# Rotary attention in even and odd halves on four row strips, and causal selection after the exponential in self-attention

**Trace summary.** The page is one execution under the profiler, slowest core; times in us unless marked ns, Lnnn a source line. Parts: engine busy times, 40 slices in busy tenths (PEclk is TensorE's granted clock), DMA queues, the critical chain, the costliest instruction groups (busy, mean ns, idle before and its releaser), DMA issues. The chain is left out here.

```text
span 1947.5 us, 44516 instructions
## 1 busy us (share of the span) xinstructions
PE 1595.1 (82%) x15468; PEld 1269.0 (65%) x15468; DVE 1160.1 (60%) x2717; ACT 908.4 (47%) x2675; POOL 753.3 (39%) x1108
## 2 busy tenths in 40 slices
PE   1899998759999980095899999999999568874998
PEld 0576666636666650095788788888887456654998
DVE  5444543633444438965766766767776457666677
ACT  1455544624444430152466656556656546653332
POOL 3633320053233206423555555555555465523000
PEclk9999999869999995598999999999999779995999
DMA  4322220043323205300000000000000045420000
GB/s 108 101 84 84 75 76 12 6 117 86 101 82 98 86 3 179 108 1 1 1 1 2 0 0 0 0 0 0 0 0 1 25 132 141 133 71 1 12 16 16
DMA packets 80636, 95.52 MB, mean 49 GB/s; under 512 B 12030, under 2 KB 71646, under 8 KB 75112
## 3 DMA queue, kind: packets, MB, share of 16 engines
q1 hardware_dynamic: 79048, 88.58, 16.0%
q10 hardware_dynamic: 1440, 4.98, 0.7%
HBM read 71.07 MB, written 21.00 MB: 47 GB/s over the span
## 5 line engine op out<-in xcount | busy, mean ns | idle before, releaser
L641 DVE TENSOR_REDUCE cross_negmax<-cross_scoreA 128x4 f32<-128x512 f32 x256 | 175.9, 689 | 240.9 <-PE cross_scoreA L703 238.9
L1202 POOL TENSOR_TENSOR rot_kz<-rot_cosp,rot_sinp 64x256 f32<-64x256 f32 x256 | 195.7, 764 | 256.4 <-DVE rot_sinp L1295 246.8
L538 ACT ACTIVATE cross_expT<-cross_scoreB 128x512 f32<-128x512 f32 x256 | 151.8, 598 | 177.7 <-PE cross_scoreB L703 177.1
L1243 ACT ACTIVATE rot_probs<-rot_score,rot_negmax 128x128 f32<-128x128 f32 x512 | 181.3, 368 | 52.0 <-DVE rot_negmax L1303 51.6
L641 DVE TENSOR_REDUCE self_negmax<-self_scoreA 128x4 f32<-128x512 f32 x128 | 87.3, 684 | 140.4 <-PE self_scoreA L703 140.4
L1235 ACT COPY rot_pT<-rot_turn 128x512 f32<-128x512 f32 x128 | 75.2, 588 | 184.2 <-PE rot_turn L1380 182.7
L1212 POOL TENSOR_TENSOR rot_probs<-rot_probs,rot_inv 128x512 f32<-128x512 f32 x128 | 133.2, 1041 | 28.5 <-DVE rot_inv L1318 17.6
L1295 DVE SCALAR_TENSOR_TENSOR rot_cosp<-rot_q,v_L_attn_bq,v_rope_cos 128x256 f32<-128x256 f32 x128 | 61.8, 483 | 134.5 <-PE rot_k L898 130.8
L1371 PE MATMUL rot_score<-rot_kz,rot_qT 128*128 128x256 f32 x512 | 132.3, 381 | 0.0
L703 PE MATMUL cross_scoreA<-cross_ks,cross_qs 125*128 125x128 bf16 x1024 | 104.1, 226 | 21.7 <-DMA cross_ks<-mask_scratch 20.5
L703 PEld LDWEIGHTS cross_scoreA<-cross_ks,cross_qs 125*128 125x128 bf16 x1024 | 66.6, 101 | 67.6 <-issue 47.5
(11 more groups left out here) (313 smaller groups left out, 4677.6 us busy)
## 6 DMA issues: line engine op xcount, KB each, us to landing
stack_scratch<-cross_part SPq DMA_DIRECT2D x32, 384.0 KB, 5.0
cross_qs<-stack_scratch SPq DMA_DIRECT2D x64, 192.0 KB
cross_ks<-stack_scratch SPq DMA_DIRECT2D x64, 192.0 KB
stack_scratch<-self_part SPq DMA_DIRECT2D x16, 384.0 KB, 4.6
self_qs<-stack_scratch SPq DMA_DIRECT2D x32, 192.0 KB
self_ks<-stack_scratch SPq DMA_DIRECT2D x32, 192.0 KB
bf_w_up<-in_L_ffn_up_weights SPq DMA_DIRECT2D x9, 512.0 KB, 4.0
bf_w_down<-in_L_ffn_down_weights ACTq DMA_DIRECT2D x9, 512.0 KB, 4.2
```

The source lines that it names most:

```text
L538: act.activation(expT[:, j % 4, :], scoreB[j % 2][:], ACT.Exp).then_inc(exp_done, 1)
L641: dve.tensor_reduce(to, scoreA[u % 2][:].rearrange("p (h k) -> p h k", h=G), AX.X, ALU.max, negate=True).then_inc(max_done, 1)
L1202: pool.tensor_tensor(kz[r, q, k, :, i, :], cosp[r, k % 2, 1, :].rearrange("p (b t) -> p b t", b=2), sinp[r, k % 2, 1, :].rearrange("p (b t ...
L1243: act.activation(probs[:, k % 4, i * S:(i + 1) * S], scoreb[k % 2][:, i * S:(i + 1) * S], ACT.Exp, bias=negmax[:, k % 4, i:i + 1], accum_o ...
```

**Old kernel.**

| | us |
|---|---|
| median time of three runs | 1955.13 |
| time of the profiled execution | 1949.28 |
| span of its profile | 1947.5 |
| span's busy time: TensorE / VectorE / ScalarE / GpSimd | 1595.1 / 1160.1 / 908.4 / 753.3 |
| rotary stage, 1000 to 1400 us: score units read by VectorE | 84 |
| the same, 1100 to 1200 us: TensorE / VectorE / ScalarE / GpSimd busy | 96.8 / 70.8 / 59.3 / 55.9 |
| self-attention, 100 to 260 us: score units read by VectorE | 75 |
| the same, 100 to 200 us: TensorE / VectorE / ScalarE / GpSimd busy | 96.3 / 50.5 / 51.7 / 37.0 |

**Task.**

```python
# 1: self-attention, 16 heads of 8; V is 512 wide, so 32 a head
Q = split(x); K = split(x @ Wk + bk); V = split(x @ Wv + bv)
scores = einsum('bhqd,bhkd->bhqk', Q, K) + where(tril, 0, -inf)
x + gelu(softmax(scores) @ V) @ Wf + bf
# 2: cross-attention, 3: butterfly feed-forward
# 4: rotary attention, 16 heads of 64
q = split(x @ wq.T + bq); k = split(x @ wk.T + bk); v = split(x @ wv.T + bv)
rotate(t) = stack([-t[..., 1::2], t[..., ::2]], -1).reshape(t.shape)
q = q * cos + rotate(q) * sin; k = k * cos + rotate(k) * sin   # cos, sin by position and place
scores = where(triu(k=1), -inf, einsum('bhqd,bhkd->bhqk', q, k))
(softmax(scores / 8) @ v) @ wo.T + bo
# 5: cross-attention, 6: mixture of experts
```

**Patch.** In the rotary stage the rows of `wq` and `wk` are ordered so that the 128 rows of one product hold the even dimensions of four heads, 32 rows each, and those of another the odd ones. The swapped weights go; VectorE multiplies both halves by cosine and by sine, and GpSimd adds one to the other with the halves exchanged. The bias of q and k enters as one bf16 matmul ahead of each product, from three bf16 parts; that of v goes through `woT` once and is added to `x`. The scores of four heads are made side by side: each head lies in 32 rows (a strip) of the array and has its PSUM bank, even and odd halves are added in PSUM, and a group of 16 heads of one sequence is issued at once. The row sums of the exponentials move from ScalarE to a reduction on VectorE. The loop over pairs is unrolled, q and k share one PSUM bank in turn.

In self-attention scores B have no mask matmul; GpSimd puts zero for the later tokens into the exponentials, and the product with V waits for that.

```diff
+            def keep_past(n, j):
+
+                pool.wait_ge(exp_done, 8 * n + j + 1)
+                seen = expT[:, j % 4, :].rearrange("p (h q) -> p h q", h=G)
+                pool.affine_select(out=seen, in_=seen, compare_op=ALU.is_ge, fill=0.0, base=0,
+                                   pattern=[[0, G], [1, S]], channel_multiplier=-1).then_inc(kept, 1)
...
+                alone = kind == "cross1" or (own and ready is b_ready)
                 for i in range(G):
                     h = head(g, i)
                     mm = pe.matmul(out[:, i * S:(i + 1) * S], stationary[0:rows, n % LANES, h, b * S:(b + 1) * S],
                                    moving[0:rows, n % LANES, h, b * S:(b + 1) * S],
-                                   start=(kind == "cross1"), stop=(kind == "cross1" or i == G - 1))
+                                   start=alone, stop=(alone or i == G - 1))
...
-                mask_product(scoreB[j % 2], n, j // 4, True)
+                if masked:
+                    mask_product(scoreB[j % 2], n, j // 4, True)
...
-        queries = ["L1_attn_bq", "L1_attn_bq_swapped"]
-        split = ["wqT", "wqT_swapped", "wkT", "wkT_swapped", "wvT"]
-        others = ["L1_attn_bk", "L1_attn_bk_swapped", "L1_attn_bv", "woT"]
+        con_loaded, late_loaded = sem("con_loaded"), sem("late_loaded")
+        split = ["wqT", "wkT", "wvT"]
...
+            pe.wait_ge(value_loaded, 16 * 2)
+            pe.wait_ge(copied, 2)
+            for j in range(J1):
+                mm = pe.matmul(bias_bank[0:1, S:2 * S], value_bias[:, j:j + 1], v["woT"][:, j, :], start=(j == 0), stop=(j == J1 - 1))
+            mm.then_inc(turned, 1)
+            pe.wait_ge(row_copied, 1)
+            pe.wait_ge(bias_zero, 2)
+            pe.matmul(bank[:, 0:D], wide_ones[:], row_bias[:], start=True, stop=True).then_inc(turned, 1)
...
+                        pool.wait_ge(mixed, 2 * i + 2)
+                        if u == 0 and has(n - 2):
+                            for strip in range(STRIPS):
+                                pool.wait_ge(a_ready[strip], 2 * (n - 1))
+                        pool.tensor_tensor(qk[:, n % 2, u % 2, u // 2], turns[:, i % 2, 0], turns[:, i % 2, 1, ::-1, :],
+                                           ALU.add).then_inc(rotated, 1)
...
+            def weights_of(un):
+                act.wait_ge(max_done, un + 1)
+                if un >= RING:
+                    act.wait_ge(turned, un - RING + 1)
+                strip = un % STRIPS
+                for g in range(NG):
+                    e = act.activation(probs[:, un % RING, g * S:(g + 1) * S], scoreb[strip][:, g * S:(g + 1) * S],
+                                       ACT.Exp, bias=negmax[:, un % 8, g:g + 1])
+                e.then_inc(exp_done, 1)
...
-                                           ACT.Exp, bias=negmax[:, k % 4, i:i + 1],
-                                           accum_out=sums[:, k % 4, i:i + 1]).then_inc(exp_done, 1)
...
+                dve.tensor_reduce(sums[:, at:at + 2, :], probs[:, at:at + 2, :].rearrange("p u (h k) -> p u h k", h=NG),
+                                  AX.X, ALU.add).then_inc(sum_done, 1)
+                dve.wait_ge(sum_done, d + 1)
+                dve.reciprocal(inv[:, at:at + 2, :], sums[:, at:at + 2, :]).then_inc(inv_done, 1)
...
-                        for s, bk, bias in ((0, qb, "L1_attn_bq"), (1, kb, "L1_attn_bk")):
-                            for dst, o, name, table in ((cosp, 0, bias, "rope_cos"), (sinp, W2, bias + "_swapped", "rope_sin")):
-                                dve.scalar_tensor_tensor(
-                                    dst[:, k % 2, s, :].rearrange("p (b t) -> p b t", b=2),
-                                    bk[:, o:o + W2].rearrange("p (b t) -> p b t", b=2), v[name][:, k:k + 1],
-                                    v[table][:].unsqueeze(1).to_broadcast([P, 2, S]), ALU.add, ALU.mult).then_inc(mixed, 1)
...
+                        of = projb[:].rearrange("p (h b t) -> p h b t", h=2, b=2)
+                        for k, table in enumerate(("rope_cos", "rope_sin")):
+                            dve.tensor_tensor(turns[:, i % 2, k].rearrange("p h (b t) -> p h b t", b=2), of,
+                                              v[table][:].unsqueeze(2).to_broadcast([P, 2, 2, S]), ALU.mult).then_inc(mixed, 1)
...
+            def scores(n, b):
+                first = 8 * n + 4 * b
+                if b == 0:
+                    pe.wait_ge(rotated, 8 * (n + 1))
+                if first:
+                    pe.wait_ge(exp_done, first)
+                for out in scoreb:
+                    pe.matmul(out[:].rearrange("p (h k) -> p h k", h=NG), identb[:],
+                              v["causal"][:].unsqueeze(1).to_broadcast([P, NG, S]), start=True, stop=False)
+                at = slice(b * S, (b + 1) * S)
+                for g in range(NG):
+                    for half in range(2):
+                        for strip in range(STRIPS):
+                            rows = slice(32 * strip, 32 * strip + 32)
+                            mm = pe.matmul(scoreb[strip][:, g * S:(g + 1) * S], qk[rows, n % 2, 0, g, half, at],
+                                           qk[rows, n % 2, 1, g, half, at], start=False, stop=(g == NG - 1 and half == 1))
+                            if g == NG - 1 and half == 1:
+                                mm.then_inc(a_ready[strip], 1)
+
+            def project(n, u):
+                i = 8 * n + u
+                if u == 0:
+                    pe.wait_ge(hT_ready, n + 1)
+                if i:
+                    pe.wait_ge(mixed, 2 * i)
+                w, of = v["wqT" if u % 2 == 0 else "wkT"], [hT[:, n % 2, k, :] for k in range(2)]
+                for half in range(2):
+                    out, j = projb[:, half * W2:(half + 1) * W2], u // 2 * 2 + half
+                    pe.matmul(out, v["qk_bias"][:, 8 * (u % 2) + j, :], v["ones_bf"][:], start=True, stop=False)
+                    mm = split_product(pe, out, [w[:, k, j, :] for k in range(2)], of, start=False)
+                mm.then_inc(projected, 1)
...
+            def weigh(un):
+                n, b, strip = un // 8, un // 4 % 2, un % STRIPS
+                pe.wait_ge(pT_ready, un + 1)
+                if un % 8 == 0:
+                    pe.wait_ge(v_ready, 4 * (n + 1))
+                if un % 2 == 0 and un:
+                    pe.wait_ge(o_ready, un // 2)
+                for g in range(NG):
+                    h = NG * g + strip
+                    col = ((strip % 2) * 2 + g // 2) * S
+                    mm = pe.matmul(outb[64 * (g % 2):64 * (g % 2) + 64, col:col + S], vals[:, n % 3, b, h * HD1:(h + 1) * HD1],
+                                   pT[:, un % 2, g * S:(g + 1) * S], start=True, stop=True)
+                mm.then_inc(pv_done, 1)
...
-                        for bk, w in ((qb, "wqT"), (kb, "wkT")):
-                            turned_x = [hT[:, q, i, :] for i in range(2)]
-                            split_product(pe, bk[:, 0:W2], [v[w][:, i, k, :] for i in range(2)], turned_x)
-                            mm = split_product(pe, bk[:, W2:2 * W2], [v[w + "_swapped"][:, i, k, :] for i in range(2)], turned_x)
-                        mm.then_inc(projected, 1)
...
-                        out = scoreb[k % 2]
-                        pe.matmul(out[:].rearrange("p (h k) -> p h k", h=G), identb[:],
-                                  v["causal"][:].unsqueeze(1).to_broadcast([P, G, S]), start=True, stop=False)
-                        for i in range(2):
-                            j = 2 * g + i
-                            mm = pe.matmul(out[:, i * W2:(i + 1) * W2], qT[:, p, j, b * S:(b + 1) * S],
-                                           kz[:, p, j, b, :, :].rearrange("p h t -> p (h t)"), start=False, stop=(i == 1))
-                        mm.then_inc(a_ready, 1)
...
+            for t in range(STEPS):
+                for u in range(8):
+                    un = unit(t, u, 4)
+                    if exists(un):
+                        turn(un)
+                    un = unit(t, u, 5)
+                    if exists(un):
+                        weigh(un)
+                    if u % 4 == 0 and has(t - 2):
+                        scores(t - 2, u // 4)
+                    if has(t - 1):
+                        project(t - 1, u)
+                        if u in (0, 1, 3, 4):
+                            values(t - 1, (0, 1, 3, 4).index(u))
+                    if u == 2 and has(t - 3):
+                        out_projection(t - 3, 0)
+                    if u == 5 and has(t):
+                        mix("x", 0, t)
                         pe.wait_ge(ln_done, 2 * (t + 1))
                         for b in range(2):
-                            mm = pe.transpose(mixb[:, b * S:(b + 1) * S], xn[:, p, b, :], ident[:])
+                            mm = pe.transpose(mixb[:, b * S:(b + 1) * S], xn[:, t % 2, b, :], ident[:])
                         mm.then_inc(xT_ready, 1)
```

(69 more changed lines are left out.)

428 lines of the change are left out of this document (188 added, 240 removed).

**Forecast.** The prediction took TensorE to bound the rotary stage and self-attention: 1955 - 97 (rotary) - 24 (self-attention) + 2 (preparation) + 10 (coupling and ramps) = 1846 us, with 1810 to 1900 us in 8 cases of 10.

**After the run.** Slower: a run takes 26.5% more time than it did.

| | before | after |
|---|---|---|
| median time, us (4 runs each) | 1954.74 | 2473.6 |
| ratio, with 95% interval | | 1.2648 (1.2626 to 1.267) |
| span of the profile, us | 1947.5 | 2472.3 |
| first and last scores of self-attention, us | 53.4 / 316.9 | 53.2 / 304.6 |
| first matmul of the feed-forward stage, us | 829.7 | 818.0 |

The kernel became 519 us slower. Self-attention ends 12 us earlier, and the stages between it and the rotary stage keep that lead, so that all of the loss, and more, lies in the rotary stage: from first to last matmul it takes some 1170 us in place of 630. A pair of sequences takes 72 us, averaged from the first to the last of the 32 score groups (1117 us are 15.5 pairs). Counted in the same way, the kernel before takes 36.8 (584.8 us for 127 of 128 units); the 38.1 of the prediction are the middle of its stage.

What follows compares the result with a forecast made beforehand.

Steps and rivals of the forecast that it cites:

- the 38.1 of the prediction: Rotary stage before the change: time of a pair in us, from 84 units in 400 us at 4.76 us a unit.
- TensorE bounds the rotary stage: Rotary stage: TensorE, busy 96.8 of 100 us, sets the time; what shortens its chain shortens the stage.
- 31 us for TensorE and 26 us for VectorE: Rotary stage: work per pair after the change; TensorE falls to 31 us, VectorE stays near 26 and comes second.
- gave back 1 us a pair for a shared bank: Rotary stage: q and k share a bank, so 1 us is returned, making 32 us a pair.
- 10 us in all for coupling: Whole kernel: coupling and ramps that the forecaster couldn't see add 10 us.
- The way to slower that I named: Rotary scores: 128-column weight loads come one after another, 3 us more a pair, kernel near 1990 us; slower had chance 0.11.
- the 1.75 us that I had used: Rotary scores of one sequence: small float32 matmuls side by side in row strips; 3.5 us a pair.
- Self-attention: Self-attention stage: a mask matmul of 0.22 us goes in each of 128 units, 28 us; 24 us counted.
- as estimated (0.6): Self-attention: GpSimd gains about 0.6 us a unit and has room.
- Preparing biases and weights: Preparation of biases and weights: adds about 2 us.
- 97 us less 10 for coupling: Rotary stage saves 16 x 6 = 97 us; coupling and ramps take back 10 us.

**Why the prediction was wrong.**

I forecast 1846 us, 109 us less than before; measured were 2473.6 us, 519 us more.

**The main cause** is a ring of waits through TensorE, VectorE and GpSimd, in every second slot through ScalarE too. It is made by the order in which each engine takes its work inside a slot. The projection of slot u waits for the transposes and the product with V that stand ahead of it on TensorE; these transposes wait for GpSimd's scaling in slot u-1; that scaling stands behind GpSimd's addition of the rotated halves in slot u-1, which needs VectorE's multiplications and so the projection of slot u-1. Every slot so costs the sum of these steps, 9 us on average, and a pair 72 us, where the kernel before takes 37. In every second slot ScalarE's copy of the output bank (the PSUM bank of the product with V) adds to it: it is queued behind the copy of the fresh transposes, in some slots behind exponentials too. With only GpSimd's two blocks exchanged, the scaling ahead of the addition, the kernel took 2073.8 us, with the output copy moved to the head of ScalarE's slot as well 1960.5 us: 513 of the 519 us, with not one instruction fewer. With a third order changed, VectorE's subtraction for the low part of the turned x ahead of its multiplications, it took 1889.3 us. A useless addition of 1.22 us in each slot on GpSimd, which is idle for three quarters of the stage, cost 186 us.

**The step that failed** was "TensorE bounds the rotary stage", carried over from the kernel before to the kernel after. I summed the work of each engine for a pair, 31 us for TensorE and 26 us for VectorE, took the larger one and gave back 1 us a pair for a shared bank. The sum of TensorE was right: with the three orders changed, its busy time over the stage is 493 us, 31 us a pair, and it was 596 us before. VectorE's is 376 us, 23.5 a pair. But a sum of work is only a lower bound. What a pair takes is the larger of that and the longest ring of waits, and I never walked one. The 1 us that I gave back for the bank that q and k share covers only the direct wait, and that is small: with the three orders changed, the weight loads of the projections wait 2.3 us in 200 for the multiplications. I also allowed 10 us in all for coupling that I couldn't see; it was several hundred.

**Why the kernel before had no such ring** can be read from its trace and source; it was not tested apart. There, too, GpSimd writes k ahead of scaling, and the path from the projection over VectorE (1.7 us), GpSimd's two writes (1.6 us) and its scaling (1.04 us) to the transposes is no shorter. Here it is in the timeline of the kernel before, and the wait for the scaling in 400 us of the stage (1000 to 1400 us: total, times, longest):

```profile
1107.39 0.36 PE L896 MATMUL rot_q<-rot_hT,v_wqT 128*128 128x256 f32 x1
...
1109.17 0.48 DVE L1295 SCALAR_TENSOR_TENSOR rot_cosp<-rot_q,v_L_attn_bq,v_rope_cos 128x256 f32<-128x256 f32 x1 [0.99 <-PE rot_k L898]
...
1110.91 1.61 POOL L1202 TENSOR_TENSOR rot_kz<-rot_cosp,rot_sinp 64x256 f32<-64x256 f32 x2 [2.81 <-DVE rot_sinp L1295]
...
1112.60 1.04 POOL L1212 TENSOR_TENSOR rot_probs<-rot_probs,rot_inv 128x512 f32<-128x512 f32 x1
...
1113.71 0.64 PE L1380 MATMUL rot_turn<-v_ident,rot_probs 128*128 128x128 f32 x4
```

```profile
PEld rot_turn L1380 <- POOL rot_probs L1212: 8.1, 26, 0.5
```

From the start of a projection to the transposes that need its slot's scaling are 6.3 us. But the projection stands at the head of TensorE's slot, and the transposes behind it and the scores, so that these are the transposes of the next slot, with a further projection between. The ring has two slots to close, 9.5 us, and in 400 us of the stage TensorE's weight loads wait 8.1 us for the scaling. The change puts the transposes at the head and leaves one slot, and in a kernel where TensorE's slot is some 4 us of work, the path, 5.3 us from the start of a projection to the start of the transposes, doesn't fit.

**The clock** multiplied the loss. I had no term for it. While TensorE waits in every slot its granted clock is 0.74 on average, and the same 5472 records keep it busy 698 us in place of 493 us. With nothing changed in TensorE's instructions the clock over the stage rises to 0.92 with two of the orders changed and to 0.96 with all three, so it is a consequence, and up to 204 us of the loss are matmuls of the ring at the lower of the two levels. How much of it would remain at the whole clock no run here can show. The Trainium skill, page TensorE: Matmul & The Clock Gate, section "What's actually happening", puts it that "the default state is throttled, and activity releases the throttle"; by that rule, the trace agrees: TensorE stands idle from 1257.1 to 1260.8 us, its granted clock is 0.50 from 1261.0 to 1264.4 us, while it works without a pause, and 1.00 from there on, through the scores of a sequence.

**The way to slower that I named** did not happen. I feared that weight loads of 128 columns make the strips run one behind another, 6.9 us for the scores of a sequence; the trace has 1.99 us at the whole clock, 14% over the 1.75 us that I had used. The kernel did become slower, but by another mechanism, and the price that I gave, near 1990 us, is off by 480 us.

**Self-attention** went the forecast way, with 60% of the size. I counted 24 us of the 28 us that 128 mask matmuls of 0.22 us take; with this part alone the kernel took 1937.7 us where the kernel before took 1952.1, 14.4 us less. The select operation costs 0.64 us, as estimated (0.6), but products with V now also wait for it.

**Preparing biases and weights** was priced at 2 us and cost nothing that can be seen: the feed-forward stage begins 11.7 us earlier with the whole change, and 12.2 us earlier with the self-attention part alone. From there to the first matmul of the rotary stage are 68.3 us with the whole change and 74.6 before it, 6 us less, which the prediction had not counted; what saves them was not tested.

**What the change is worth** with the order put right: 1889.3 us, 48 us less than with the self-attention part alone. I had forecast 97 us less 10 for coupling. A pair takes 35.0 us where I had forecast 32, and TensorE works 31 of them; what is left is waits, from 1200 to 1400 us 22.2 us for the copy of the output bank and 7.4 us of the scores for the rotated halves.

**What to carry to other kernels.**

Before summing the work of a software pipeline, walk its rings: take one instruction, follow what it waits for back over all engines, and count both the "is ready" waits and the instructions that merely stand ahead in each engine's own order, until you are back at the same instruction some slots earlier; the time of the path divided by the slots that it spans is a bound like the busy time of an engine. When a stage slows down and no engine is full, look for releasers that name each other in a circle, and try the cheapest cut first: put work whose inputs have long been ready ahead of work that waits for fresh ones. Adding a known piece of work to an engine that is mostly idle tells in one run whether that engine is on the ring.

**What the runs showed of the hardware.**

Four row strips of float32 matmuls (32 rows, 128 columns in and out, each strip into a bank of its own) pass at 31 ns a record at the whole clock. Records of all 128 rows with the same 128 columns in and out follow each other at 113 ns (16 of them in an output projection of the kernel before, 1.81 us from its start to the next), so that four strips are worth a factor of 3.6. The Trainium skill, page TensorE: Matmul & The Clock Gate, section "Measured speedup vs the span model", has 3.07 for four row strips with 512 columns in; the measurement here, at 128, is somewhat better.

Weight loads of 32 rows and 128 columns show 188 ns where those of 128 rows and 128 columns of the kernel before show 190 ns: the number of rows plays no part here. The Trainium skill, page TensorE: Matmul & The Clock Gate, section "LDWEIGHTS (loading the stationary operand)", says so, and the trace agrees.

I had not expected how far a halved clock reaches: in the kernel with GpSimd's scaling and ScalarE's output copy moved ahead (1960.5 us), the clock fell to 1.2 GHz within a wait of 3.13 us ahead of an output projection, and its 3.55 us of matmuls and those behind it, up to 1225 us, ran at the lower level. Curing that one wait, by an earlier subtraction on VectorE, took 71 us off the whole, 4.4 us a pair, where the wait itself was 3.1.
